# Turning the softmax maxima on VectorE, and a new way for the turned output

## What was changed

The maxima are kept in blocks of 32 columns (16 used, the rest cleared once). VectorE transposes the 128x32 block itself in 32x32 blocks, so the shift lies on all partitions in four pieces; four DMAs instead of one put them into `q_stack`. The minus sign moves into the row of `k_terms`. TensorE's turn of the maxima and ScalarE's copy of them are gone. The turned output goes into a `ps_t` bank, at step 5 instead of 3; ScalarE copies it to `turned` in SBUF, VectorE takes the reciprocals of the sums, GpSimd multiplies. GpSimd also places the values in `v_one`, which ScalarE did.

```diff
-        pool.memset(k_terms[:, :, SHIFT_SLOT, :].bitcast(F32), 1.0).then_inc(terms_set, 1)
+        pool.memset(k_terms[:, :, SHIFT_SLOT, :].bitcast(F32), -1.0).then_inc(terms_set, 1)
...
-    MAX_STEP = 3
-    OUT_STEP = 3
+    OUT_STEP = 5
+    BLOCK = 32
...
-        maxima = sb("maxima", [P, 2, UNITS], F32)
-        shift = sb("shift", [UNITS, 2, P], F32R)
+        maxima = sb("maxima", [P, 2, BLOCK], F32R)
+        shift = sb("shift", [P, 2, BLOCK], F32R)
+        turned = sb("turned", [P, 2, T], F32)
...
+                if not (fixed(n) and n == 0):
+                    sp.wait_ge(v_placed, n)
...
             def load_shift(g, par, made):
-                sp.wait_ge(t_freed, made)
-                sp.dma_start(q_stack[SHIFT_SLOT:P:ROWS, g, :].bitcast(F32),
-                             shift[:, par, :].bitcast(F32)).then_inc(shift_loaded, 16)
+                sp.wait_ge(shift_made, made)
+                rows = q_stack[SHIFT_SLOT:P:ROWS, g, :].rearrange("j (n c q) -> j n c q", n=NB, q=BLOCK)
+                for c in range(P // BLOCK):
+                    sp.dma_start(rows[:, :, c, :].bitcast(F32),
+                                 shift[c * BLOCK:c * BLOCK + UNITS, par, :].bitcast(F32)).then_inc(shift_loaded, 16)
...
-                pool.wait_ge(s_freed, out_use(n + 1, 0)[0] + 1)
+                pool.wait_ge(normalised, n * 2 + 2)
...
+            def place_values(n, par):
+                pool.wait_ge(v_loaded, n * 16 + 16)
+                if not (fixed(n) and n < 2):
+                    pool.wait_ge(pv_done, n * (2 * UNITS) - 2 * UNITS)
+                pool.tensor_tensor(v_one[:, par, :, :, PAIR_ROWS:PAIR_ROWS + DH],
+                                   v_in[:, :, :].rearrange("p n (h d) -> p n h d", d=DH),
+                                   ones[:, 0:DH].rearrange("p (a b d) -> p a b d", a=1, b=1).broadcast_to(
+                                       [P, NB, HEADS, DH]), ALU.mult).then_inc(v_placed, 1)
+            def normalise(n, par, i):
+                pool.wait_ge(recip_ready, n * 2 + (i + 1))
+                values = turned[:, i, :].rearrange("p (c r) -> p c r", r=ROWS)[:, :, 0:2 * PAIR_ROWS].rearrange(
+                    "p c (i r) -> p c i r", r=PAIR_ROWS)[:, :, :, 0:DH]
+                rb = recip[:, i].rearrange("p c (i o) -> p c i o", o=1).broadcast_to([P, NB * GROUP, 2, DH])
+                pool.tensor_tensor(attn[:, par, i].rearrange("p n j i d -> p (n j) i d"), values, rb,
+                                   ALU.mult).then_inc(normalised, 1)
...
                 if not at_start(b):
                     take_picks(b - 1)
                     gather(b - 1)
+                    normalise(b - 1, 1 - par, 1)
                     add_up(b - 1, 1 - par)
+                if has_next(b):
+                    place_values(b + 1, 1 - par)
                 if prepares(b):
                     split_q(pool, b + 2, par)
                     split_k(pool, b + 2, par)
+                normalise(b, par, 0)
...
-            def turn_maxima(unit, at, par, read):
-                pe.wait_ge(s_freed, read)
-                t_free(unit)
-                pe.transpose(ps_t[0:UNITS, at, 0:P], maxima[:, par, :], ident[:, :]).then_inc(t_filled, 1)
             def turn_output(use, at, pairs):
                 pe.wait_ge(oT_ready, pairs)
-                s_free(use)
-                turn_blocks(ps_s[:, at, 0, :], oT[:, :].rearrange("p (n q) -> p n q", q=P)).then_inc(s_filled, 1)
-            use = 0
+                t_free(use)
+                turn_blocks(ps_t[:, at, :], oT[:, :].rearrange("p (n q) -> p n q", q=P)).then_inc(t_filled, 1)
...
-                    pe.wait_ge(shift_loaded, G * 16 + 16)
+                    pe.wait_ge(shift_loaded, G * (16 * P // BLOCK) + 16 * P // BLOCK)
...
-                        if s == MAX_STEP and not at_end(b, g):
-                            turn_maxima(*max_use(b, r, g), (g + 1) % 2, maxima_read(b, g))
+                            plain_pair(*pair_use(b1, g1 + 2, k1 // 2), (g1 + 2) % GROUPS, k1)
+                        scores_turned(b, g, 2 * s + 1)
                         if s == OUT_STEP and g % 2 == 0 and not at_start(b, g):
-                            turn_output(*s_use(b, "out", g), b * 2 + g // 2)
+                            turn_output(*out_use(b, g), b * 2 + g // 2)
...
-            def place_values(n, par):
-                act.wait_ge(v_loaded, n * 16 + 16)
-                act.activation(v_one[:, par, :, :, PAIR_ROWS:PAIR_ROWS + DH],
-                               v_in[:, :, :].rearrange("p n (h d) -> p n h d", d=DH), ACT.Copy).then_inc(v_placed, 1)
-            def make_shift(unit, at, par):
-                act.wait_ge(t_filled, unit + 1)
-                act.activation(shift[:, par, :], ps_t[0:UNITS, at, 0:P], ACT.Copy, scale=-1.0).then_inc(t_freed, 1)
             def read_output(b, g):
                 act.wait_ge(pv_done, b * (2 * UNITS) + (g + 2) * (2 * NB))
-                if not (fixed(b) and b == 0 and g == 0):
-                    act.wait_ge(recip_ready, b * 2 + g // 2)
                 act.activation(oT[:, :], ps_out[:, :], ACT.Copy).then_inc(oT_ready, 1)
-            place_values(0, 0)
-            make_shift(0, 0, 0)
+            def read_turned(use, at, n, i):
+                act.wait_ge(t_filled, use + 1)
+                if not (fixed(n) and n == 0):
+                    act.wait_ge(normalised, n * 2 + (i - 1))
+                act.activation(turned[:, i, :], ps_t[:, at, :], ACT.Copy).then_inc(t_freed, 1)
...
-                        if k == 2 * MAX_STEP + 1 and not at_end(b, g):
-                            make_shift(*max_use(b, r, g), (g + 1) % 2)
                         if k == 5 and g == 2:
                             read_output(b, 0)
-                        if (g, k) == PLACE_AT and has_next(b):
-                            place_values(b + 1, 1 - par)
+                        if k == 2 * OUT_STEP + 1 and g == 2:
+                            read_turned(*out_use(b, g), b, 0)
+                        if k == 2 * OUT_STEP + 1 and g == 0 and not at_start(b):
+                            read_turned(*out_use(b, g), b - 1, 1)
...
-            def finish_output(use, at, n, g, par):
-                dve.wait_ge(s_filled, use + 1)
-                o = ps_s[:, at, 0, :].rearrange("p (c r) -> p c r", r=ROWS)
-                dve.reciprocal(recip[:, :, :], o[:, :, DH:2 * PAIR_ROWS:PAIR_ROWS]).then_inc(recip_ready, 1)
-                if not (fixed(n) and n < 2):
-                    dve.wait_ge(total_step, (n - 1) * TOTAL)
-                dve.wait_ge(recip_ready, n * 2 + (g // 2 + 1))
-                values = o[:, :, 0:2 * PAIR_ROWS].rearrange("p c (i r) -> p c i r", r=PAIR_ROWS)[:, :, :, 0:DH]
-                rb = recip[:, :, :].rearrange("p c (i o) -> p c i o", o=1).broadcast_to([P, NB * GROUP, 2, DH])
-                op = dve.tensor_tensor(attn[:, par, g // 2].rearrange("p n j i d -> p (n j) i d"), values, rb, ALU.mult)
-                op.then_inc(s_freed, 1)
+            def make_shift(b, g, par):
+                G = b * GROUPS + g
+                dve.wait_ge(s_freed, G * PAIRS + PAIRS)
+                if not (fixed(G) and G < 2):
+                    dve.wait_ge(shift_loaded, G * (16 * P // BLOCK) - 16 * P // BLOCK)
+                dve.transpose(shift[:, par, :].bitcast(F32), maxima[:, par, :].bitcast(F32)).then_inc(shift_made, 1)
+            def invert_sums(use, n, i):
+                dve.wait_ge(t_freed, use + 1)
+                sums = turned[:, i, :].rearrange("p (c r) -> p c r", r=ROWS)[:, :, DH:2 * PAIR_ROWS:PAIR_ROWS]
+                dve.reciprocal(recip[:, i], sums).then_inc(recip_ready, 1)
...
-                            take_maxima(*s_use(b, "pair", g, k), g % 2, k)
-                        if 2 * k + LATE == 2 * OUT_STEP and g == 2:
-                            finish_output(*s_use(b, "out", g), b, 0, par)
-                        if 2 * k + LATE == 2 * OUT_STEP and g == 0 and not at_start(b):
-                            finish_output(*s_use(b, "out", g), b - 1, 2, 1 - par)
+                            take_maxima(*pair_use(b, g + 2, k), g % 2, k)
+                        if k == 0 and not at_end(b, g):
+                            make_shift(b, g + 1, (g + 1) % 2)
+                    if g == 2:
+                        invert_sums(out_use(b, g)[0], b, 0)
+                    if g == 0 and not at_start(b):
+                        invert_sums(out_use(b, g)[0], b - 1, 1)
```

More of the change, by code:

```diff
@@ L205, in attention_block @@
         env[k] for k in ("B", "T", "D", "NB", "DH", "HEADS", "GROUPS", "ROWS", "G_ALL"))
-    routed_dram, base_dram, ident, picks, slots, y_stored, TILES = (
-        env[k] for k in ("routed_dram", "base_dram", "ident", "picks", "slots", "y_stored", "TILES"))
+    routed_dram, base_dram, ident, picks, slots, y_stored, TILES, ones = (
+        env[k] for k in ("routed_dram", "base_dram", "ident", "picks", "slots", "y_stored", "TILES", "ones"))
     UNITS = GROUP * NB
@@ L232, in attention_block @@
```

(110 more changed lines are left out.)

## The computation

```python
# x: (16, 512, 128) float32, H = 16 heads of 8
def attn(xn, ln_g, ln_b, Wq, bq, Wk, bk, Wv, bv):
    ...
    q = (xn @ Wq + bq).reshape(B, T, H, D // H)
    k = (xn @ Wk + bk).reshape(B, T, H, D // H)
    v = (xn @ Wv + bv).reshape(B, T, H, D // H)
    attn = jnp.einsum('bnhd,bmhd->bnmh', q, k) * D_H ** -0.5
    w = jax.nn.softmax(attn, axis=2)
    return jnp.einsum('bnmh,bmhd->bnhd', w, v).reshape(B, T, D)

x = x + attn(xn, ...) + ffn(xn, ...)   # ffn: 2 of 8 experts per token and 2 shared ones
```

## The kernel as it stood

| | before |
|---|---|
| median of the runs | 1123.04 us |
| profiled execution, its span | 1123.24 us, 1121.3 us |
| TensorE busy, whole span | 1047.2 us (93%) |
| VectorE busy, whole span | 952.9 us (85%) |
| ScalarE busy, whole span | 866.2 us (77%) |
| GpSimd busy, whole span | 548.4 us (49%) |
| busy in 540 to 620 us of the span: TensorE, VectorE, ScalarE, GpSimd | 78.68, 78.90, 72.78, 41.92 us |
| granted TensorE clock in that stretch | 1.00 of full speed |

### Profiler output for the unedited kernel

The page is one execution under the profiler, slowest core; times in us unless marked ns, Lnnn a source line. Parts: engine busy times, 40 slices in busy tenths (PEclk is TensorE's granted clock), DMA queues, the critical chain, the costliest instruction groups (busy, mean ns, idle before and its releaser), DMA issues.

```text
span 1121.3 us, 26361 instructions
## 1 busy us (share of the span) xinstructions
PE 1047.2 (93%) x8319; PEld 563.0 (50%) x8319; DVE 952.9 (85%) x1333; ACT 866.2 (77%) x1678; POOL 548.4 (49%) x579
## 2 busy tenths in 40 slices
PE   4489999997999999889999999999999999999997
PEld 2267777775778888633333333333333333333333
DVE  6868876555878788799999999999999999999992
ACT  4446566655777777559998989899888989988896
POOL 0467777504433333216644644654464366446532
PEclk9589999998999999969999999999999999999999
DMA  8125556555776666414543444354344445444420
GB/s 256 34 76 176 187 200 234 168 179 164 211 201 180 183 178 191 120 46 100 123 97 75 121 110 108 87 124 96 81 115 112 106 87 124 96 84 119 96 54 25
DMA packets 124434, 143.63 MB, mean 128 GB/s; under 512 B 12384, under 2 KB 78368, under 8 KB 124320
## 3 DMA queue, kind: packets, MB, share of 16 engines
q1 hardware_dynamic: 116128, 125.34, 42.5%
q0 software_dynamic: 8192, 16.79, 5.1%
HBM read 64.46 MB, written 43.55 MB: 96 GB/s over the span
## 4 chain that ended last, share of the span: by engine, by line
PE 43%; issue 5%; DVE 4%; ACT 3%; POOL 1%; DMA 1%; SPq 0%; ACTq 0%; POOLq 0%; DVEq 0%
PE ps_out L525 20%; PE ps_t L507 20%; DVE maxima L642 4%; PE ps_s L488 2%; ACT probs L621 2%; ACT oT L606 1%; PE ps_t L535 1%; PE ps_s L497 1%; POOL routed L425 1%; DMA v_in<-v_dram 1%; POOL total L448 0%; DMA routed<-routed_dram,slot_tile 0%; SPq L165 0%; ACTq L617 0%; POOL total L440 0%
## 5 line engine op out<-in xcount | busy, mean ns | idle before, releaser
L642 DVE TENSOR_REDUCE maxima<-ps_s 128x2 f32<-128x1024 f32 x512 | 587.8, 1217 | 13.8 <-PE ps_s L497 12.6
L621 ACT ACTIVATE probs<-ps_t 128x512 f32<-128x512 f32 x1024 | 539.1, 600 | 62.7 <-PE ps_t L507 52.0
L507 PE MATMUL ps_t<-q_stack,k_stack 32*128 32x512 f32 x1024 | 324.8, 499 | 1.8 <-ACT probs L621 1.3
L525 PE MATMUL ps_out<-probs,v_one 128*18 128x256 f32 x4096 | 322.7, 387 | 1.9 <-issue 1.9
L497 PE MATMUL ps_s<-k_stack,q_stack 32*128 32x512 f32 x1024 | 261.4, 508 | 7.1 <-DVE maxima L642 4.7
L507 PEld LDWEIGHTS ps_t<-q_stack,k_stack 32*128 32x128 f32 x1024 | 148.2, 183 | 230.1 <-issue 119.7
L1089 POOL DMA_INDIRECT slots_dram<-xn,slot_in x128 | 134.1, 1048 | 86.1 <-issue 43.1
L1580 POOL TENSOR_TENSOR t_w<-tile_w_raw,t_w 128x768 fp32r<-128x768 f32 x39 | 72.6, 1863 | 155.3 <-ACT t_w L1676 155.3
L425 POOL DMA_INDIRECT routed<-routed_dram,slot_tile x128 | 122.0, 953 | 36.5 <-issue 34.2
L525 PEld LDWEIGHTS ps_out<-probs,v_one 128*18 128x18 f32 x4096 | 69.2, 96 | 122.7 <-ACT probs L621 63.6
L497 PEld LDWEIGHTS ps_s<-k_stack,q_stack 32*128 32x128 f32 x1024 | 96.6, 186 | 15.4 <-DVE maxima L642 11.4
(11 more groups left out here) (170 smaller groups left out, 1503.6 us busy)
## 6 DMA issues: line engine op xcount, KB each, us to landing
k_stack<-k_terms SPq DMA_DIRECT2D x64, 256.0 KB, 3.8
q_stack<-q_terms SPq DMA_DIRECT2D x64, 256.0 KB, 4.4
tile_w_raw<-experts_dram SPq DMA_DIRECT2D x39, 384.0 KB, 3.3
tile_xt<-slots_dram SPq DMA_DIRECT2D x39, 256.0 KB, 3.8
routed_dram<-y_out SPq DMA_DIRECT2D x39, 256.0 KB, 3.3
xn<-x_dram SPq DMA_DIRECT2D x16, 256.0 KB, 5.3
scale_of<-scale_dram SPq DMA_DIRECT2D x16, 256.0 KB, 3.7
s_res<-x_dram SPq DMA_DIRECT2D x16, 256.0 KB, 3.0
```

The lines of the kernel that those rows point to most:

```text
L507: pe.matmul(ps_t[:, at, :], k_stack[rows, g, m * P:(m + 1) * P], q_stack[rows, g, :], start=True, stop=True, tile_position=(j * ROWS, 0)). ...
L525: mm = pe.matmul(ps_out[j * ROWS:j * ROWS + 2 * PAIR_ROWS, cols], v_one[:, par, m, g * GROUP + j, c0:c0 + 2 * PAIR_ROWS], probs[:, m, j, c ...
L621: act.activation(probs[:, m, j, :], ps_t[:, at, :], ACT.Exp).then_inc(t_freed, 1)
L642: dve.tensor_reduce(maxima[:, par, j * NB + n:(j + 1) * NB + n + 1:NB], ps_s[:, at], AX_X, ALU.max).then_inc(s_freed, 1)
```

## On the chip

The kernel needs nearly the same time, 0.47% less.

The changed kernel took 1118.52 us, the median of five runs (1117.25 to 1120.35), against 1123.73 us in the runs of the kernel before taken along with it: a ratio of 0.9953, 95% interval 0.9936 to 0.9970, or 5 us faster. The profiled execution took 1120.35 us with a span of 1118.5 us; before, it was 1123.24 and 1121.3 us. One execution among those of the experiments, of the kernel with shortened reductions, took 4747.8 us where its four others took 1116 to 1122 us; it is left out of that ratio, and its cause is not known.

The account below looks back on a forecast made before the run. The prediction took VectorE's row maxima to bound the attention stage. Saving 13 us (multiplication) and 10 (pauses), less 10 (transposes), gave 13, with a few more 16 us: 1107 us, range 1095 to 1126.

Parts of the forecast that it names:

- VectorE sets the pace: Attention stage: VectorE's 507 row maxima, busy 582.2 us with 13.6 us idle ahead, limit it; exponentials and matmuls close behind.
- 13 us for the multiplication: Attention output: the multiplication leaves VectorE, 424 ns x31, 13.2 us saved.
- 10 us for the pauses at the output and the values: VectorE's waits around the turned output and ScalarE's placing of the values: 10 of 13.6 us idle counted as saved.
- ScalarE's second copy: Turned output: ScalarE gets 32 readings of a turned bank, with room for them, so no cost was counted.
- 10 us for 64 transposes: Maxima on VectorE: 64 new transposes of 128x32, estimated at 0.15 us each, 10 us added.
- A few more: TensorE's turn of the maxima and wait for the copied output no longer delay the next pair: gain from 13 to 16 us.
- GpSimd's order is free in the loop: Attention output: GpSimd takes over the multiplication and has room for it; no cost was counted.
- The shift: Four DMA issues for one, landing 1.8 us later; if 64 groups each wait 0.7 us, 45 us lost, ending at 1152 us.

## Review

### Why the prediction was wrong

The main cause of the measured outcome, 5 us faster with 16 forecast: the change shortened the loop where it took work from TensorE and ScalarE, 38.95 to 38.17 us for each of 16 batch elements (9.3 us between the first exponential and the end of the last in the profiled executions), and gave 5.6 us back after the last exponential (7.9 to 13.5 us), nearly all of it because GpSimd multiplied ahead of its other sums. What it took from VectorE was worth nothing. With GpSimd's order mended for the last batch element alone the kernel took 1112.9 us, and 8.7 us instead of 13.5 after the last exponential. That the time fell at all, as forecast, was luck of the sum: the gain came from the term that it held for small.

- **"VectorE sets the pace", read from 582.2 us of reductions with only 13.6 us idle ahead of them: wrong, and the step that failed first.** (The loop goes through four groups of heads for a batch element, and a group is eight steps of two exponentials.) With VectorE's reductions halved in the kernel before, its busy time fell from 78.90 to 49.16 us of 80 and all groups kept their length (sum of four 38.96 us against 38.95). Before the change VectorE was busy some 38.4 of the 38.95 us of a batch element: nearly full, and still waiting for the scores. The profile before had a sign of it: the chain of work that ended last ran through TensorE for 43% of the span and through VectorE for 4%. The Trainium skill, in "Perfetto Trace Analysis", section "Identifying the Most-Contended Engine", says that the engine with the highest occupancy is the most contended and should be optimized first, where TensorE's headroom is judged by MFU (its arithmetic as a share of its peak) and its weight loads, not by its matmuls' busy time. By that rule one comes to VectorE here (78.90 us of 80, ScalarE 72.78, TensorE's weight loads 30.52), and the measurement decides against it.
- **13 us for the multiplication and 10 us for the pauses at the output and the values: not gained.** The multiplication left VectorE, the pauses stayed. With the output's new way and the placing of the values alone the kernel took 1130.6 us, 7 us more than before, and VectorE's idle time ahead of the maxima rose from 13.6 to 30.4 us. The pauses were TensorE's and ScalarE's time at the output: the step with the copy of `ps_out` took 1.45 us where the same step of the other groups took 0.97, and the turn took 0.65 us. The change moved the turn from step 3 to step 5 and added ScalarE's second copy (622 ns), which the prediction put at nothing because ScalarE had room; a group with an output took 10.10 us before and after. With a quarter of turn and copy it took 9.78 us. Of the pauses only the one at the values was real gain, 0.22 us per batch element (3.5 us in all).
- **10 us for 64 transposes: right in size, wrong in effect.** They measured 204 ns each, 13.0 us; each delayed VectorE's next reduction by 0.12 us, some 8 us in all, and the kernel paid nothing for it. With VectorE's transposes and the four DMAs alone it took 1116.0 us, 7.5 us less than before by the medians and 8.5 by the ratio of 0.9924, though VectorE had more to do.
- **"A few more" (3 us) for TensorE's turn of the maxima, called off the limit: this was most of the gain.** A step with the turn took 1.54 us, without it 1.28; in two groups of four and 16 batch elements, 8.6 us by the groups' lengths. How much of this is TensorE's turn (280 ns) and how much ScalarE's copy of it (250 ns) stays open, as both went together. In the groups with an output, which kept their 10.10 us when only the maxima's way was changed, it lay in the wait for the copied output and cost nothing.
- **The end was not looked at.** That GpSimd's order is free in the loop was right; nothing waits for it there. For the last batch element it is the end of the kernel: 2.04 + 1.26 + 1.26 us of products and sums came to stand behind the last output, and ScalarE's second copy and GpSimd's longer multiplication added 0.8 us.
- **The shift (four DMA issues where there was one, as the way to a loss): rightly held to be no danger.** Four issues of 0.53 us, and TensorE never waited for them between 500 and 1100 us.

### What to carry to other kernels

A busy share near 99% (78.90 of 80 us) does not say that the engine sets the pace: if it still idles on another engine's results, look whether the chain of work that ended last runs through it, and take work away from it alone (half a reduction is one number) to see whether the period moves. Compare the steps of the loop that have an extra instruction with those that don't, and look at what moved rather than at what went. An engine that is free in the loop can own the end: what its queue holds behind the last result is added to the time in full.

### What the runs showed that was not expected

The granted clock halved (2.4 to 1.2 GHz) for short stretches inside the loop: for 3.4 us at 1039 us before the change, for 6.8 us at 797 us after it. Over a stretch of 80 us TensorE was busy some 98% of the time, but shortly ahead of both it had stood still. Before and after:

```profile
1037.30 0.61 PE L525 MATMUL ps_out<-probs,v_one 128*18 128x256 f32 x2 [1.88 <-issue]
...
796.43 0.49 PE L527 MATMUL ps_t<-q_stack,k_stack 32*128 32x512 f32 x1 [1.38 <-ACT probs L619]
```

The same holds for the five other kernels with such a stretch in the loop (pauses of 1.1 to 2.9 us ahead of it); the kernel with GpSimd's order mended had in the loop neither a pause above 0.6 us nor a stretch at half clock. Three further pauses of 0.9 to 1.2 us, one of them in the kernel before, were followed by none. What made TensorE pause is open. With the pause, the groups struck took 3.0 us (13.08 against 10.10) and 3.6 us (12.23 and 10.43 against 10.10 and 8.98) more than the others. In the kernel with GpSimd's order mended, first to last exponential took 613.2 us against 615.4 us with the same group medians. Single profiles should be compared by medians of groups, not by spans.
